# Routed feed-forward stages: tiles taken in twos on TensorE

### Which function is being tuned?

```python
buf = jnp.zeros((E * cap + 1, Dx), x.dtype).at[safe].set(x_rep)
buf = buf[:-1].reshape(E, cap, Dx)
z = 2.0 * buf
z = z * jax.lax.rsqrt(jnp.mean(z * z, axis=-1, keepdims=True) + EPS)
z = z * norm_w[:, None, :]
gu = jnp.einsum('ecd,ehd->ech', z, w13)
g, u = jnp.split(gu, 2, axis=-1)
y = buf + ALPHA * jnp.einsum('ech,edh->ecd', jax.nn.silu(g) * u, w2)
```

### What was edited?

Tiles are put in groups: the first alone, then two by two. TensorE transposes both tiles of the next group, forms the 128-row products of both tiles of this group, then the 64-row products of both, then the second products of both tiles of the group before. ScalarE and VectorE follow the same order. Transposed rows and hidden tiles get four buffers, the first weights four in place of three. A path for weights that aren't packed in 128 rows, which no stage takes, is removed.

```diff
-    NX, NY, NW, LAG = 16, 4, 3, 12
+    NX, NY, NW, LAG = 16, 4, 4, 12
+    NT_X = NH = 4
+    GROUPS = [(0,)] + [tuple(range(j, min(j + 2, T))) for j in range(1, T, 2)]
...
+            def expand_upper(j):
+                pe.wait_ge(xT_ready, j + 1)
+                pe.wait_ge(loaded[j % NW], 16 * LOADS * (j // NW + 1))
+                if j >= 2:
+                    pe.wait_ge(hidden_done, j - 1)
                 for t in range(PAIRS):
                     for a in range(2):
...
+                        nc.tensor.matmul(to(j, t + a * PAIRS), w1[j % NW][:, t + a * PAIRS, :], xT[j % NT_X][:, 0, :],
+                                         start=(t == 0), stop=True, skip_group_check=True)
+
+            def expand_rest(j):
                 for t in range(PAIRS):
                     for a in range(2):
                         rows = slice(a * REST, (a + 1) * REST)
...
+                        ins = nc.tensor.matmul(to(j, t + a * PAIRS), w1[j % NW][rows, 2 * PAIRS + t, :],
+                                               xT[j % NT_X][rows, 1, :], start=False, stop=True, skip_group_check=True)
+                ins.then_inc(first_done, 1)
...
-            for j in range(T):
-                expert[j] = pe.value_load(route.expert[0:1, j:j + 1], min_val=0, max_val=E - 1)
-                if j + 1 < T:
-                    turn(j + 1)
...
-                if j >= 1:
-                    project(j - 1)
-            project(T - 1)
+            for n, group in enumerate(GROUPS):
+                for j in group:
+                    expert[j] = pe.value_load(route.expert[0:1, j:j + 1], min_val=0, max_val=E - 1)
+                for j in GROUPS[n + 1] if n + 1 < len(GROUPS) else ():
+                    turn(j)
+                for j in group:
+                    expand_upper(j)
+                for j in group:
+                    expand_rest(j)
+                for j in GROUPS[n - 1] if n else ():
+                    project(j)
+            for j in GROUPS[-1]:
+                project(j)
...
+            def take_rows(j):
+                act.wait_ge(turned_done, j + 1)
+                if j >= NT_X:
+                    act.wait_ge(first_done, j - NT_X + 1)
...
+                if ex.nw is not None:
+                    act.wait_ge(loaded[j % NW], 16 * LOADS * (j // NW + 1))
...
+            take_rows(0)
+            for n, group in enumerate(GROUPS):
+                for j in GROUPS[n + 1] if n + 1 < len(GROUPS) else ():
+                    take_rows(j)
+                for j in group:
+                    bend(j)
...
+            for n, group in enumerate(GROUPS):
+                if ex.gated:
+                    for j in group:
+                        multiply(j)
+                for i in GROUPS[n - 1] if n else ():
+                    finish(i)
+            for i in GROUPS[-1]:
+                finish(i)
```

More of the change, by code:

```diff
@@ L823, in routed_mlp_stage @@
     BANKS = 2 if HT == 2 else -(-HT // 4)
-    NX, NY, NW, LAG = 16, 4, 3, 12
[L825 to L828, removed]
+    NX, NY, NW, LAG = 16, 4, 4, 12
+    NT_X = NH = 4
+    LOADS = 1 + (ex.nw is not None)
     PAIRS = GATES * HT // 2
+    GROUPS = [(0,)] + [tuple(range(j, min(j + 2, T))) for j in range(1, T, 2)]
+    assert ex.paired
     with kit.stage(what) as ctx:
         x = [kit.sb(ctx, f"x{u}", [ROWS, route.width]) for u in range(NX)]
-        xT = [kit.sb(ctx, f"xT{u}", [K0, HALVES, ROWS]) for u in range(2)]
-        w1 = [kit.sb(ctx, f"w1_{u}", [FULL, 3 * PAIRS, 128] if paired else [K0, HALVES, ex.W]) for u in range(NW)]
+        xT = [kit.sb(ctx, f"xT{u}", [FULL, HALVES, ROWS]) for u in range(NT_X)]
+        w1 = [kit.sb(ctx, f"w1_{u}", [FULL, 3 * PAIRS, 128]) for u in range(NW)]
         nw = [kit.sb(ctx, f"nw{u}", [FULL, HALVES]) for u in range(NW)]
         gate = [kit.sb(ctx, f"gate{u}", [128, HT, ROWS]) for u in range(2)] if ex.gated else None
-        hidden = [kit.sb(ctx, f"hidden{u}", [128, HT, ROWS]) for u in range(2)]
+        hidden = [kit.sb(ctx, f"hidden{u}", [128, HT, ROWS]) for u in range(NH)]
         lowered = [kit.sb(ctx, f"lowered{u}", [ROWS, D], BF16) for u in range(2)] if low else None
         y = [kit.sb(ctx, f"y{u}", [ROWS, D]) for u in range(NY)]
-        turned = [kit.ps(ctx, f"turned{u}", [FULL if paired else KP, HALVES, 256]) for u in range(2)]
+        turned = [kit.ps(ctx, f"turned{u}", [FULL, HALVES, 256]) for u in range(2)]
         first = [[kit.ps(ctx, f"first{u}_{a}", [128, BANKS, 4, ROWS]) for a in range(GATES)] for u in range(2)]
@@ L845, in routed_mlp_stage @@
         loaded = [kit.sem(ctx, f"loaded{u}") for u in range(NW)]
-        chain, ones_set, turned_done, xT_ready, first_done, gate_done, hidden_done, second_done, lowered_done, y_done = (
-            kit.sem(ctx, n) for n in ("chain", "ones_set", "turned_done", "xT_ready", "first_done", "gate_done",
+        chain, turned_done, xT_ready, first_done, gate_done, hidden_done, second_done, lowered_done, y_done = (
+            kit.sem(ctx, n) for n in ("chain", "turned_done", "xT_ready", "first_done", "gate_done",
                                       "hidden_done", "second_done", "lowered_done", "y_done"))
@@ L859, in _ @@
                     sp.wait_ge(first_done, j - NW + 1)
[L860 to L867, removed]
+                sp.dma_start(w1[u][:].rearrange("r t w -> r (t w)"), ex.w1[ds(e, 1)]
+                             .rearrange("a r w -> (a r) w")).then_inc(loaded[u], 16)
                 if ex.nw is not None:
@@ L891, in turn, with to @@
                     pe.wait_ge(xT_ready, j - 1)
-                cut = FULL if paired else KP
                 for k in range(HALVES):
-                    ins = nc.tensor.transpose(turned[j % 2][:, k, 0:ROWS], x[j % NX][:, k * cut:(k + 1) * cut], kit.ident[:])
+                    ins = nc.tensor.transpose(turned[j % 2][:, k, 0:ROWS], x[j % NX][:, k * FULL:(k + 1) * FULL], kit.ident[:])
                 ins.then_inc(turned_done, 1)
[L897 to L903, removed]
+            def to(j, t):
+                if ex.gated:
+                    return first[j % 2][t // HT][:, 0, t % HT, :]
+                return first[j % 2][0][:, t // PAIRS, t % PAIRS, :]
+            def expand_upper(j):
[3 more added lines that the diff above has]
+                    pe.wait_ge(hidden_done, j - 1)
                 for t in range(PAIRS):
                     for a in range(2):
-                        nc.tensor.matmul(to(t + a * PAIRS), of[:, t + a * PAIRS, :], at[:, 0, :], start=(t == 0), stop=True,
-                                         skip_group_check=True)
+                        nc.tensor.matmul(to(j, t + a * PAIRS), w1[j % NW][:, t + a * PAIRS, :], xT[j % NT_X][:, 0, :],
+                                         start=(t == 0), stop=True, skip_group_check=True)
+            def expand_rest(j):
                 for t in range(PAIRS):
@@ L911, in expand @@
                         rows = slice(a * REST, (a + 1) * REST)
-                        ins = nc.tensor.matmul(to(t + a * PAIRS), of[rows, 2 * PAIRS + t, :], at[rows, 1, :],
-                                               start=False, stop=True, skip_group_check=True)
-                return ins
+                        ins = nc.tensor.matmul(to(j, t + a * PAIRS), w1[j % NW][rows, 2 * PAIRS + t, :],
+                                               xT[j % NT_X][rows, 1, :], start=False, stop=True, skip_group_check=True)
+                ins.then_inc(first_done, 1)
             def project(j):
@@ L920, in project @@
                 for t in range(HT):
-                    ins = nc.tensor.matmul(second[j % 2][:, 0:D], hidden[j % 2][:, t, :],
+                    ins = nc.tensor.matmul(second[j % 2][:, 0:D], hidden[j % NH][:, t, :],
                                            ex.w2[:, ds(expert[j], 1), t, :].rearrange("p a w -> p (a w)"), start=(t == 0),
@@ L955, in _ @@
             nc.scalar.preload_act_table(func)
[L956 to L962, removed]
-                    if g is not None:
[L964 to L970, removed]
-                    else:
[L972 to L979, removed]
-                    if i >= 2:
[L981 to L995, removed]
@@ new lines, in take_rows @@
+            def take_rows(j):
+                act.wait_ge(turned_done, j + 1)
+                if j >= NT_X:
+                    act.wait_ge(first_done, j - NT_X + 1)
+                to, of = xT[j % NT_X], turned[j % 2]
+                if g is None and ex.nw is None:
+                    nc.scalar.activation(to[:], of[:, :, 0:ROWS], ACT.Copy).then_inc(xT_ready, 1)
+                    return
+                if ex.nw is not None:
+                    act.wait_ge(loaded[j % NW], 16 * LOADS * (j // NW + 1))
+                for k in range(HALVES):
+                    if g is not None:
+                        ins = nc.scalar.activation(to[:, k], of[:, k, 0:ROWS], ACT.Identity, bias=b[:, k:k + 1],
+                                                   scale=g[:, k:k + 1])
```

(71 more changed lines are left out.)

### Where does the old version spend its time?

One profiled execution on the slowest core, in us unless ns is written; L12 is line 12 of the kernel. 1 busy time (PEld: TensorE's weight loads), 2 busy tenths in 40 slices (PEclk: granted clock), 3 DMA queues, 4 the chain that ended last, 5 costly groups with the idle time before them and its releaser, 6 DMA issues. The chain is left out here.

```text
span 2278.9 us, 36311 instructions
## 1 busy us (share of the span) xinstructions
PE 1683.8 (74%) x12222; PEld 1362.8 (60%) x12238; DVE 1253.7 (55%) x2614; ACT 1053.5 (46%) x2190; POOL 416.9 (18%) x551
## 2 busy tenths in 40 slices
PE   3699969958824499876499676664984798489995
PEld 2366658646613255565499444443773697479995
DVE  6488853351167799968423659997217211633223
ACT  4578743323335588864122248873422354422221
POOL 0342100007710000001242100000000332034431
PEclk9799969879965699987799887775996799789998
DMA  4200010216530000003465100000004553357775
GB/s 86 75 20 20 22 27 3 66 37 177 168 114 1 6 6 6 3 2 87 150 226 183 66 4 8 7 3 1 13 8 127 156 185 124 115 176 225 221 214 193
DMA packets 137248, 189.86 MB, mean 83 GB/s; under 512 B 51661, under 2 KB 111213, under 8 KB 137069
## 3 DMA queue, kind: packets, MB, share of 16 engines
q1 hardware_dynamic: 116289, 146.91, 21.1%
q0 software_dynamic: 15360, 36.72, 5.6%
q10 hardware_dynamic: 5420, 3.91, 0.7%
HBM read 150.21 MB, written 33.68 MB: 81 GB/s over the span
## 5 line engine op out<-in xcount | busy, mean ns | idle before, releaser
L1014 DVE TENSOR_TENSOR 36_l3f_mlp_hidden<-36_l3f_mlp_gate,36_l3f_mlp_first 128x512 f32<-128x512 f32 x51 | 35.1, 688 | 172.5 <-ACT 36_l3f_mlp_gate L992 105.2
L907 PE MATMUL 36_l3f_mlp_first<-36_l3f_mlp_xT,36_l3f_mlp_w 128*128 128x128 f32 x816 | 100.6, 277 | 0.0
L907 PEld LDWEIGHTS 36_l3f_mlp_first<-36_l3f_mlp_xT,36_l3f_mlp_w 128*128 128x128 f32 x816 | 96.4, 194 | 0.0
L1309 PE MATMUL 2_performer_p_u<-perf_proj,2_performer_yT 128*87 128x512 f32 (+1 forms) x204 | 84.5, 554 | 7.3 <-DVE 2_performer_arg L1470 6.2
L992 ACT ACTIVATE 36_l3f_mlp_gate<-36_l3f_mlp_first 128x512 f32<-128x512 f32 x51 | 30.5, 597 | 115.2 <-PE 36_l3f_mlp_first L912 115.2
L1030 DVE TENSOR_SCALAR 9_l0f_mlp_y<-9_l0f_mlp_second,l0f_routing_weight 128x192 f32<-128x192 f32 x51 | 21.3, 418 | 112.2 <-DMA l0f_results<-9_l0f_mlp_y,l0f_routing_put 81.2
L1028 DVE TENSOR_TENSOR 32_l3a_mlp_y<-32_l3a_mlp_second,l3a_experts_b_rows 128x192 f32<-128x192 f32 x29 | 10.4, 358 | 130.2 <-issue 95.6
L921 PE MATMUL 36_l3f_mlp_second<-l3f_experts_w,36_l3f_mlp_hidden 128*128 x408 | 79.9, 339 | 0.0
L2671 ACT ACTIVATE l1a_p<-14_pla_f,l1a_recip 128x87 int16<-128x87 f32 x272 | 71.7, 353 | 9.2 <-DVE l1a_recip L2746 9.2
L988 ACT ACTIVATE 32_l3a_mlp_hidden<-32_l3a_mlp_first,l3a_experts_b_cols 128x128 f32<-128x128 f32 x174 | 48.1, 375 | 60.1 <-PE 32_l3a_mlp_first L912 59.9
L1014 DVE TENSOR_TENSOR 22_l1f_mlp_hidden<-22_l1f_mlp_gate,22_l1f_mlp_first 128x512 f32<-128x512 f32 x29 | 20.0, 688 | 99.7 <-ACT 22_l1f_mlp_gate L992 99.7
(11 more groups left out here) (933 smaller groups left out, 4948.4 us busy)
## 6 DMA issues: line engine op xcount, KB each, us to landing
36_l3f_mlp_w<-in_L_ffn_w_dram SPq DMA_DIRECT2D x51, 768.0 KB
22_l1f_mlp_w<-in_L_ffn_w_dram SPq DMA_DIRECT2D x29, 768.0 KB, 5.0
32_l3a_mlp_w<-in_L_attn_W_dram SPq DMA_DIRECT2D x29, 576.0 KB, 3.9
9_l0f_mlp_w<-in_L_ffn_down_w_dram SPq DMA_DIRECT2D x51, 192.0 KB
l3a_experts_w<-in_L_attn_W_dram SPq DMA_DIRECT2D x8, 576.0 KB, 8.3
l1a_blocks<-l1a_qkb SPq DMA_DIRECT2D x192, 5.4 KB, 1.8
l1f_experts_w<-in_L_ffn_w_dram SPq DMA_DIRECT2D x8, 384.0 KB, 6.2
l2a_blocks<-l2a_qkb SPq DMA_DIRECT2D x192, 5.4 KB, 1.8
```

The costliest lines, as they stand in the source:

```text
L907: nc.tensor.matmul(to(t + a * PAIRS), of[:, t + a * PAIRS, :], at[:, 0, :], start=(t == 0), stop=True, skip_group_check=True)
L1014: v.tensor_tensor(hidden[j % 2][:], gate[j % 2][:], first[j % 2][1][:, 0, 0:HT, :], ALU.mult).then_inc(hidden_done, 1)
L1309: ins = t.matmul(p_u[:, k, 0:(EIGHT - h) * M], yT[b % 2][:, k, :], proj[:, h:EIGHT, :].rearrange("p h m -> p (h m)"), start=True, stop=True)
```

### What were the times without the change?

| what | us |
|---|---|
| median of 3 runs | 2284.58 |
| the profiled execution | 2280.63 |
| its span on the chip | 2278.9 |
| TensorE busy | 1683.8 (74%) |
| VectorE, ScalarE, GpSimd busy | 1253.7, 1053.5, 416.9 |
| first products of l0f (51 tiles) start from .. to | 516.7 .. 638.5 |
| of l1f (29 tiles) | 1123.7 .. 1255.2 |
| of l3a (29 tiles) | 1792.4 .. 1922.1 |
| of l3f (51 tiles) | 2019.2 .. 2251.2 |
| GpSimd in l0f: one put, one take, each after 0.30 idle | 0.98, 0.97 |
| a 768 KB load of l1f's first weights, issue to landing (median) | 5.0 |

### What was expected?

The prediction took TensorE to bound three of four routed stages and GpSimd the first. Of 10.6 to 20.7 us for 53 pairs it took 18 us, gave back 2 us for filling, and forecast 2268 us, range 2256 to 2282.

### Did it help?

The edit saved 0.65% of the run time.

With the change the kernel took 2272.97 us (median of 8 runs, 2263.81 to 2276.81) against 2286.56 us of the kernel before in the same comparison: a ratio of 0.9935, 95% interval 0.9918 to 0.9952, or 13.6 us less (11 to 19 by the interval). The execution that was profiled, the fastest of the eight, took 2263.81 us, with a span of 2262.1 us where it was 2278.9 us, 16.8 us less. Its mean granted TensorE clock is 0.851, as before.

A forecast was written before the change was run, and what follows sets the result against it.

The forecast's parts named there:

- What bounds the stages: Four routed stages: TensorE bounds three, the last at 4.55 us per tile; GpSimd's put and take, about 2.56 us, bound the first.
- How the price was found: Tile blocks in TensorE: time beyond their products, 0.20 us for 64-row, 0.09 for 128-row, 0.10 for second products, paid once per pair.
- The size of the saving: Three TensorE-bound stages, 53 pairs: 0.20 to 0.39 us per pair, so 10.6 to 20.7 us, taken as 18 us.
- the two shares outside the 64-row block: 128-row and second products: 0.09 and 0.10 us per block, saved too if all three blocks follow, making 0.39 us per pair.
- the 0.29 us named: Round trip through 64 rows, forecast for follow-up runs: 0.20 us of the 64-row block and 0.09 us of the 128-row block.
- The fill: Start of each stage: filling its first pairs gives back 2 us, an estimate.
- The sum: Whole kernel: 18 us saved, 2 us given back, predicted 2268 us, range 2256 to 2282.
- The outcome given the best chance: Whole kernel: faster by over 0.5%, chance 0.68, against 0.22 within 0.5% and 0.10 slower.
- The way to slower: Last stage: ScalarE waits for paired weight loads; at 7 us each, about 28 us more, near 2300 us; slower had chance 0.10.

### Why was the prediction right, and which of its terms were off?

The main cause: TensorE pays about 0.40 us each time that it goes from 128-row products into 64-row products and back, and the change pays this once for two tiles where it was paid for each. In the last routed stage two tiles took 9.18 us before and 8.79 us after. With the 64-row blocks alone taken apart again the pair took 9.19 us, and the kernel 2289.94 us, no faster than before (ratio 1.0026); with one more such round trip put into each tile of the kernel before a tile took 4.99 us in place of 4.59, and the kernel 2332.22 us (ratio 1.0207). The deeper buffers alone left it at 2285.92 us (ratio 1.0002), against the 2284.99 us of the kernel before in the comparison of these runs.

- **What bounds the stages: right.** The prediction took three of the four routed stages as bound by TensorE and the first by GpSimd's puts and takes. The three became 4.8, 2.9 and 8.3 us shorter. The first stayed at 133.9 us (133.8 before), though TensorE was busy some 9 us less in it: GpSimd sends its 51 takes and 51 puts one after the other almost without a wait, and from the first to the last that took 131.1 us (130.9 before). The 4.55 us per tile that the prediction read for the last stage came of dividing about 50 steps by 51 tiles; the step is 4.59 us, which changes nothing in its sum.
- **How the price was found: right.** The same kind of block was seen with 16 and with 4 products in two stages, and the line through both left a fixed 0.20 us for the 64-row block, 0.09 for the 128-row products and 0.10 for the second products. All three were saved once per pair: 0.20, 0.09 and 0.09 us.
- **The size of the saving: somewhat low.** It gave 10.6 to 20.7 us for 53 pairs and took 18. The pairs measure 0.39 us each in the last stage and 0.40 us in the other two, so 20.7 us or a little more, the upper end. What was left open was whether the two shares outside the 64-row block go with it. They do: the first second product behind 64 rows took 430 ns and the first behind transposes 328 ns, in one kernel. Where the price of a round trip was named before the later runs, this share was left out, and the 0.29 us named was 0.40.
- **The fill: too small.** The prediction gave back 2 us for the first pairs of the stages. Measured, the first products of the three bound stages start 1.4, 2.5 and 1.5 us later, counted from the first take, 5.4 us together. Three tiles, in place of two, are transposed ahead of the first products: the waits for their gathers grow by 3.4 us in all (in the third stage 12.2 us in three waits, before 10.3 us in two), and the transposes themselves add about 0.48 us in each stage. A run bears the size out: with the 64-row blocks alone taken apart the pair costs what it did before, the late start stays, and the kernel took 5.0 us more than before (2.7 to 9.1). No run put these transposes later, so that they are the cause is read from the traces.
- **The sum.** 20.7 less 5.4 is 15.3 us; the three stages show 16.0, the profiled executions 16.8, and the medians 13.6 us (11 to 19 by the interval). The forecast was 16.6 us less, from 2284.58 to 2268 us; the kernel took 2272.97 us. That the forecast came so near is in part luck: a saving about 3 us too low and a fill about 3 us too low went against each other. The outcome given the best chance, faster by over 0.5%, came (0.65%), though the interval begins at 0.48%.
- **The way to slower: did not come.** The fear was that loads asked for in pairs would hold up ScalarE and, behind it, TensorE. ScalarE does wait for them, 150.7 us in the last stage, and such a load landed later than before (6.3 against 5.0 us in the second stage, where the loads are as large). It has the room: in the steady stretch of the last stage TensorE was busy 219.74 of 220 us.

The granted clock takes no part in the price of a pair: it was 1.00 in the steady stretches of the second and last stage in both kernels, and 0.99 to 1.00 in the third. In the first 128-row block of these stages it was 0.50 to 0.61, before and after; that block became 0.55 us shorter in the second stage (0.51 before, 0.61 after) and 0.21 us longer in the last (0.61 and 0.57), which is part of what the sum above leaves over.

The Trainium skill, "TensorEngine Tiling (Array Packing)", Key Properties, says that a change of the tiling mode, not just of the tile, drains TensorE. The traces agree that the change is what costs: each round trip through 64 rows takes 0.39 to 0.40 us, while within a block the 64-row products go from one half of the partitions to the other at 0.056 us each, and transposes and second products, which keep to 128 rows, follow each other at no price. The Trainium skill gives no duration there, and that draining is what takes the time no run here shows.

### What carries over to other kernels?

Where products on 64 and on 128 rows alternate on a busy TensorE, group them: count the round trips in the steady stretch and price each by a measured one (0.40 us here, float32, clock 1.00). The price is found without a run where the trace has the same block at two lengths: the part that doesn't grow with the count is what joining can save. Count the fill of each stage apart: what is moved ahead of the first product is waited for there, and here it took back a quarter of the gain.

### What did the runs show of the hardware?

The price of a round trip lies in three blocks: the 64-row block starts 0.09 us later than the 128-row products ahead of it account for, it takes 0.20 us more than its own products, and the first block behind it 0.10 us more. It was the same for 8, 16 and 32 products in a block. That speaks against a rival: the 64-row products add to the results of the 128-row products, and a wait for those would shrink as the block between grows.

Single products around the pair of the profile after, in its timeline in short windows, show that the way in and the way out cost alike:

```profile
2160.41 0.28 PE L902 MATMUL 36_l3f_mlp_first<-36_l3f_mlp_xT,36_l3f_mlp_w 128*128 128x128 f32 x1
2160.62 0.38 PE L909 MATMUL 36_l3f_mlp_first<-36_l3f_mlp_xT,36_l3f_mlp_w 64*128 64x128 f32 x2
2160.83 0.39 PE L909 MATMUL 36_l3f_mlp_first<-36_l3f_mlp_xT,36_l3f_mlp_w 64*128 64x128 f32 x4
...
2162.40 0.28 PE L909 MATMUL 36_l3f_mlp_first<-36_l3f_mlp_xT,36_l3f_mlp_w 64*128 64x128 f32 x2
2162.60 0.43 PE L918 MATMUL 36_l3f_mlp_second<-l3f_experts_w,36_l3f_mlp_hidden 128*128 x1
2162.87 0.49 PE L918 MATMUL 36_l3f_mlp_second<-l3f_experts_w,36_l3f_mlp_hidden 128*128 x2
```

Inside a block a 128-row product, and likewise two 64-row products on different halves, follow the one before after 0.11 us, and a second product after 0.16 us. At the change into 64 rows the next start comes after 0.21 us and the one behind it after another 0.21 us; at the change out, after 0.20 us and another 0.27 us. So each of the two changes costs about 0.20 us: the product behind it starts 0.10 us later, and the next one has to wait 0.10 us longer for it. The 0.20 us of the 64-row block are half of the one change and half of the other.

At such a change the weight load isn't ahead of its product. The timeline of the kernel with the 64-row blocks taken apart shows the loads (PEld) beside the products (PE), first behind transposes, then at a change:

```profile
2167.12 1.87 PEld L902 LDWEIGHTS 36_l3f_mlp_first<-36_l3f_mlp_xT,36_l3f_mlp_w 128*128 128x128 f32 x16
2167.22 1.95 PE L902 MATMUL 36_l3f_mlp_first<-36_l3f_mlp_xT,36_l3f_mlp_w 128*128 128x128 f32 x16
...
2170.19 1.86 PEld L902 LDWEIGHTS 36_l3f_mlp_first<-36_l3f_mlp_xT,36_l3f_mlp_w 128*128 128x128 f32 x16
2170.20 2.05 PE L902 MATMUL 36_l3f_mlp_first<-36_l3f_mlp_xT,36_l3f_mlp_w 128*128 128x128 f32 x16
```

Behind transposes the load starts 0.10 us ahead of its product, behind the 64-row block 0.01 us, and that block is 0.10 us longer. That the load which isn't ahead makes up the whole of the 0.40 us is not shown.
